# Last stage of a hybrid block: bias and residual adds on VectorE, four rounds per chunk instead of six

## The chip, the cores and the metric

The kernel runs on the 8 NeuronCores of one Trainium2 chip. The batch has 8 images and each core computes one of them with the same program; nothing passes between cores. The metric is the device time in microseconds (us) of the slowest core.

## The reference, cut to what matters

The model has two layers. Layer 0 is a group norm, a projection, a depthwise convolution, a state-space scan in four directions and a projection back. Layer 1 is attention without softmax and a feed-forward block whose products are rounded to 8-bit floats:

```python
t = to_tokens(x)                                   # 4096 tokens x 96 channels per image
t = t + attn(ln(t))                                # linear in the tokens, folded into one 97x192 matrix
t = t + ffn(ln(t))
# ffn: E5M2 = 8-bit float, F16 = half
def qlinear(x, W, b):
    y = F16(E5M2(x) @ E5M2(W).T)
    return F16(y + E5M2(b))
h = relu(qlinear(x, W1, b1))                       # 96 -> 384
y = qlinear(h, W2, b2)                             # 384 -> 96
```

The change concerns the last stage alone, which does the attention product, the second layer norm, the feed-forward block and the final sum. Its last two steps are `F16(y + b2)` and `t + that`.

## The kernel before

The program is a chain of four stages with a barrier between them. The last stage is the function `phase4` (from L1214). It is written by hand: each engine has one in-order list of instructions, and semaphores alone tie the lists together. A wait holds everything that stands behind it on the same engine.

The stage cuts the 4096 tokens into `NCH = 8` chunks of 512 tokens, each four blocks of 128 tokens. A chunk g goes through these steps, here with the tile that each writes:

- TensorE `attend`: tokens times the folded matrix, into `patt` (L1412). Left half and right half of a block are two terms of the residual. Its first half waits for room that chunk g-2 leaves, its second half for room that chunk g-1 leaves.
- ScalarE `split_att`: left terms to `x1b` (L1368).
- VectorE `residual`: right term times the scale plus `x1b`, gives `t2` (L1298), the token after attention. The trace calls the tile p_t.
- VectorE `statistics` and `aggregate`: `bst` (L1306), `mv` (L1314); ScalarE `deviation`: `sd` (L1374); VectorE `invert` and `normalise`: `rs` (L1320), `xh` (L1326).
- TensorE `transpose`: `pxt` (L1420); ScalarE `quantise`: `xq` (L1379), 8 bit.
- TensorE `hidden`: `phid` (L1427); ScalarE `hidden`: `y16` (L1384, p_y in the trace); VectorE `rectify`: `h16` (L1335, p_h), three instructions; VectorE `quantise_hidden`: `hq` (L1342), 8 bit.
- TensorE `result`: `pout` (L1436); ScalarE `result`: `o16` (L1389, p_o).
- GpSimd: `ob16 = o16 + b2` (L1284, p_ob) and `res = ob16 + t2` (L1287).
- The sync engine (SP) stores `res` in four transfers (L1274).

The order of work on VectorE, ScalarE and TensorE comes from a loop over rounds `i`. In one round each engine does different steps for different chunks. Before, a chunk is attended in round i-1, gets its residual in round i, is normalised in round i+1, transposed in i+2, goes through the hidden layer in i+3 and through the second product in i+5, and `LAST = 5` is the number of rounds after the eighth in which the pipe empties. Most tiles have two copies, indexed by `g % 2`; `h16`, `ob16`, `pxt`, `phid` and `pout` have one.

Of the kernel before, what the change touches and what calls it, by code (L numbers as in the profile page):

```python
# [8 lines left out]
ALU = mybir.AluOpType  # L9
# [19 lines left out]
NCH = L // CH  # L29
# [33 lines left out]
def need(engine, semaphore, count):  # L63

    if count > 0:
        engine.wait_ge(semaphore, count)  # L66
# [1143 lines left out]
def phase4(nc, late, ident, x1, rstd, att, out):  # L1210
# [1 line left out]

    LAST = 5
    ctx = ExitStack()
    with ctx:  # L1217
        sb, ps, sem = memory(nc, ctx)
# [2 lines left out]
        t2 = sb("p4_t2", [128, NCH, 4, C])  # L1221
# [9 lines left out]
        o16 = sb("p4_o16", [128, 2, 4, C], FP16)  # L1231
        ob16 = sb("p4_ob16", [128, 4, C], FP16)
        res = sb("p4_res", [128, 2, 4, C])
# [20 lines left out]
        o_done = sem("p4_o_done")  # L1254
# [10 lines left out]
        def chunk(e):  # L1265

            return 0 <= e < NCH

        @block.sync
        def _(sp):  # L1270
            for g in range(NCH):
                sp.wait_ge(res_done, g + 1)
                for b in range(4):
                    sp.dma_start(tokens[g // 2, g % 2, b], res[b * TB:(b + 1) * TB, g % 2, :, :].rearrange("p j c -> p (j c)")  # L1274
                                 ).then_inc(stored[g % 2], 16)
            for parity in range(2):
                sp.wait_ge(stored[parity], 64 * (NCH // 2))

        @block.gpsimd
        def _(pool):  # L1280
            for g in range(NCH):
                pool.wait_ge(o_done, g + 1)
                need(pool, res_done, g)
                nc.gpsimd.tensor_tensor(ob16[:, :, :], o16[:, g % 2, :, :], late["b2q"][:, :, :], ALU.add).then_inc(ob_done, 1)  # L1284
                pool.wait_ge(ob_done, g + 1)
                need(pool, stored[g % 2], 64 * (g // 2))
                nc.gpsimd.tensor_tensor(res[:, g % 2, :, :], ob16[:, :, :], t2[:, g, :, :], ALU.add).then_inc(res_done, 1)  # L1287

        @block.vector
        def _(dve):  # L1290
            nc.vector.memset(eps[:, :], 1e-5).then_inc(setup, 1)

            def residual(g):

                dve.wait_ge(xb_done, g + 1)
                for j in range(4):
                    right = att_bank(g, j)[:, (j % 2) * 2 * C + C:(j % 2) * 2 * C + 2 * C]
                    last = nc.vector.scalar_tensor_tensor(t2[:, g, j, :], right, rstd[:, g, j:j + 1],  # L1298
                                                          x1b[:, g % 2, j, :], ALU.mult, ALU.add)
                last.then_inc(t_done, 1)  # L1300

            def statistics(g):
                dve.wait_ge(t_done, g + 1)
                need(dve, mv_done, g)
                for j in range(4):
                    last = nc.vector.bn_stats(bst[:, j, :], t2[:, g, j, :])  # L1306
                last.then_inc(stats_done, 1)

            def aggregate(g):

                dve.wait_ge(stats_done, g + 1)
                need(dve, xh_done, g - 1)
                for j in range(4):
                    last = nc.vector.bn_aggr(mv[:, g % 2, j, :], bst[:, j, :])  # L1314
                last.then_inc(mv_done, 1)

            def invert(g):
                dve.wait_ge(sd_done, g + 1)
                need(dve, xh_done, g - 1)
                nc.vector.reciprocal(rs[:, g % 2, :], sd[:, g % 2, :]).then_inc(rs_done, 1)  # L1320

            def normalise(g):
                dve.wait_ge(rs_done, g + 1)
                need(dve, tr_mm, g - 1)
                for j in range(4):
                    last = nc.vector.tensor_scalar(xh[:, g % 2, j, :], t2[:, g, j, :], mv[:, g % 2, j, 0:1],  # L1326
                                                   rs[:, g % 2, j:j + 1], ALU.subtract, ALU.mult)
                last.then_inc(xh_done, 1)

            def rectify(g):  # L1330

                dve.wait_ge(y_done, g + 1)
                need(dve, hq_done, g)
                for m in range(3):
                    last = nc.vector.tensor_scalar(h16[:, m, :], y16[:, g % 2, m, :], late["b1q"][:, m:m + 1], 0.0,  # L1335
                                                   ALU.add, ALU.max)
                last.then_inc(h_done, 1)

            def quantise_hidden(g):
                dve.wait_ge(h_done, g + 1)  # L1340
                need(dve, out_mm, g - 1)
                nc.vector.tensor_copy(hq[:, g % 2, :, :], h16[:, :, :], saturate=False).then_inc(hq_done, 1)  # L1342

            for i in range(NCH + LAST):
                if chunk(i):
                    residual(i)
                if chunk(i - 1):
                    invert(i - 1)
                    normalise(i - 1)
                if chunk(i):  # L1350
                    statistics(i)
                if chunk(i - 3):
                    rectify(i - 3)
                if chunk(i):
                    aggregate(i)
                if chunk(i - 3):
                    quantise_hidden(i - 3)

        @block.scalar
        def _(act):  # L1360
            act.wait_ge(setup, 1)

            def split_att(g):
                act.wait_ge(att_mm, g + 1)
                need(act, t_done, g - 1)
                for j in (0, 2):
                    left = att_bank(g, j)[:, 0:4 * C].rearrange("p (j c) -> p j c", c=2 * C)[:, :, 0:C]
                    last = nc.scalar.activation(x1b[:, g % 2, j:j + 2, :], left, ACT.Copy)  # L1368
                last.then_inc(xb_done, 1)

            def deviation(g):
                act.wait_ge(mv_done, g + 1)
                need(act, rs_done, g - 1)
                nc.scalar.activation(sd[:, g % 2, :], mv[:, g % 2, :, 1], ACT.Sqrt, bias=eps[:, :]).then_inc(sd_done, 1)  # L1374

            def quantise(g):
                act.wait_ge(tr_mm, g + 1)
                need(act, hid_mm, g - 1)
                nc.scalar.activation(xq[:, g % 2, :], pxt[:, :], ACT.Copy, saturate=False).then_inc(xq_done, 1)  # L1379

            def hidden(g):
                act.wait_ge(hid_mm, g + 1)
                need(act, h_done, g - 1)
                nc.scalar.activation(y16[:, g % 2, :, :], phid[:, :, :], ACT.Copy).then_inc(y_done, 1)  # L1384

            def result(g):
                act.wait_ge(out_mm, g + 1)
                need(act, ob_done, g - 1)
                nc.scalar.activation(o16[:, g % 2, :, :], pout[:, 0:4 * C].rearrange("p (j c) -> p j c", c=C),  # L1389
                                     ACT.Copy).then_inc(o_done, 1)  # L1390

            split_att(0)
            for i in range(NCH + LAST):
                if chunk(i - 3):
                    hidden(i - 3)
                if chunk(i - 2):
                    quantise(i - 2)
                if chunk(i - 5):
                    result(i - 5)
                if chunk(i + 1):  # L1400
                    split_att(i + 1)
                if chunk(i):
                    deviation(i)

        @block.tensor
        def _(pe):
# [9 lines left out]
            def transpose(g):  # L1416
                pe.wait_ge(xh_done, g + 1)
                need(pe, xq_done, g)
                for j in range(4):
                    last = nc.tensor.transpose(pxt[:, j * 128:(j + 1) * 128], xh[:, g % 2, j, :], ident[:, :])  # L1420
                last.then_inc(tr_mm, 1)

            def hidden(g):
                pe.wait_ge(xq_done, g + 1)
                need(pe, y_done, g)
                for m in range(3):
                    last = nc.tensor.matmul(phid[:, m, :], late["w1q"][:, m * 128:(m + 1) * 128], xq[:, g % 2, :],  # L1427
                                            start=True, stop=True)
                last.then_inc(hid_mm, 1)
# [10 lines left out]
            attend(0)  # L1440
            for i in range(NCH + LAST):
                if chunk(i - 3):
                    hidden(i - 3)
                if chunk(i - 2):
                    transpose(i - 2)
                if chunk(i - 5):
                    result(i - 5)
                if chunk(i + 1):
                    attend(i + 1)


def build(nc, a, out):
# [84 lines left out]
```

## Time and profile before

| | |
|---|---|
| Time before, median of 3 runs | 1325.75 us (1323.43 to 1327.89) |
| The profiled execution's own time | 1323.28 us |
| Its span, slowest core (core 5) | 1321.5 us |
| Spans of all eight cores | 1315.5 to 1321.5 us |
| Last stage on core 5, first matmul of it to the end of the span | 1264.14 to 1321.5 us |
| TensorE busy over the span | 972.1 us |
| VectorE busy | 1106.0 us |
| ScalarE busy | 954.9 us |
| GpSimd busy | 1030.5 us |

The span runs from the first to the last instruction of a core; the time of an execution is 1.8 us more here. All times in traces below are counted from the start of the span of core 5. The last stage is short beside the rest, so it is read by itself and not by shares of the span.

### The profile page before, as it was taken

The page shows a single profiled execution, that of the slowest core. Times are in us where ns is not written, and L with a number is a line of the kernel's source. Part 1 is how long each engine was busy: PE and PEld are TensorE (multiplying, and loading weights), DVE is VectorE, ACT ScalarE, POOL GpSimd, SP SyncE. Part 2 cuts the span into 40 slices and gives each one's busy share as a digit, 9 for nine tenths or more (in the row PEclk, how much of TensorE's full clock was granted, in tenths as well). Part 3 has the DMA queues.
Part 4 walks back from the last instruction along what each step waited for, and adds up shares of the span by engine and source line. Part 5 has one row for each costly group of instructions (what it writes and reads, how often), then busy time and mean ns, then how long its engine had stood idle before and what let it go on. Part 6 is the DMA issues. An engine that isn't in the chain of part 4 may idle for free. (4 is left out here: it accounts for less than half of the span.)

```text
span 1321.5 us, 39432 instructions; the slowest of 8 cores (1315.5 to 1321.5 us)
## 1 busy us (share of the span) xinstructions
PE 972.1 (74%) x16950; PEld 730.9 (55%) x16950; DVE 1106.0 (84%) x984; ACT 954.9 (72%) x1368; POOL 1030.5 (78%) x364
## 2 busy tenths in 40 slices
PE   4985007777978776868777877878887878797875
PEld 1331006666766565656566665656666656673563
DVE  2890037899999999999999899999999999986877
ACT  3349016788978797978888888888887978785334
POOL 0000048999999999999999999999999999971404
PEclk9999558899889999989999899999898999898966
DMA  3128985647474756464667857666676676410001
GB/s 73 36 64 265 296 179 125 141 109 174 106 173 107 158 129 147 120 147 110 142 139 136 164 121 160 140 151 143 129 165 156 147 169 127 90 50 21 1 1 48
DMA packets 133460, 167.12 MB, mean 126 GB/s; under 512 B 99654, under 2 KB 101414, under 8 KB 132006
## 3 DMA queue, kind: packets, MB, share of 16 engines
q1 hardware_dynamic: 132422, 154.12, 52.6%
q10 hardware_dynamic: 864, 10.49, 2.5%
q8 instruction: 133, 2.18, 0.8%
q14 instruction: 41, 0.34, 0.1%
HBM read 132.56 MB, written 31.98 MB: 125 GB/s over the span
## 5 line engine op out<-in xcount | busy, mean ns | idle before, releaser
L730 POOL TENSOR_TENSOR u<-dtx,reps 128x2048 f32<-128x2048 f32 x192 | 873.5, 4566 | 13.8 <-DMA reps<-rows 13.7
L778 DVE TENSOR_TENSOR_SCAN arena<-dA,state,u 128x1024 f32<-128x1024 f32 x288 | 656.4, 2331 | 32.2 <-POOL u L730 27.7
L870 PE MATMUL pT<-ident,arena 128*128 128x128 f32 x3072 | 484.2, 305 | 148.0 <-ACT hT L809 73.4
L803 ACT ACTIVATE dA<-dt,Aneg 128x1024 f32<-128x1024 f32 x384 | 431.4, 1124 | 167.1 <-DVE arena L778 137.7
L870 PEld LDWEIGHTS pT<-ident,arena 128*128 128x128 f32 x3072 | 407.5, 197 | 214.3 <-ACT hT L809 98.8
L809 ACT ACTIVATE hT<-pT 128x512 f32<-128x512 f32 x768 | 418.0, 595 | 44.2 <-PE pT L870 43.2
L883 PE MATMUL ybank<-hT,arena 128*32 128x64 f32 x12288 | 280.1, 227 | 120.9 <-ACT hT L809 102.2
L883 PEld LDWEIGHTS ybank<-hT,arena 128*32 128x32 f32 x12288 | 201.2, 112 | 189.8 <-ACT hT L809 135.9
L778 DVE TENSOR_TENSOR_SCAN arena<-dA,u 128x1024 f32<-128x1024 f32 x96 | 214.1, 2273 | 67.0 <-POOL u L730 60.9
L719 POOL TENSOR_TENSOR dtx<-dt,x 128x1024 f32<-128x1024 f32 x48 | 113.6, 2366 | 171.6 <-DMA x<-xs 171.6
L760 DVE TENSOR_TENSOR arena<-pmask,ccol 128x512 f32<-128x512 f32 x128 | 80.7, 671 | 0.5 <-PE ybank L883 0.5
L1018 POOL TENSOR_TENSOR arena<-arena,p_aff 96x1024 f32<-96x1024 f32 x8 | 18.8, 2348 | 46.2 <-ACT p_aff L1144 46.2
L1284 POOL TENSOR_TENSOR p_ob<-p_o,b2q 128x384 f16<-128x384 f16 x8 | 7.9, 993 | 54.9 <-ACT p_o L1389 54.6
L430 PE MATMUL p_pconv<-p_early,p_diag 96*96 96x512 f32 x96 | 42.6, 595 | 4.9 <-ACT arena L333 4.9
L296 DVE SCALAR_TENSOR_TENSOR p_conv<-p_early,p_taps,p_conv 96x1024 f32<-96x1024 f32 x32 | 41.0, 1281 | 1.1
L782 DVE COPY pmask<-mask 128x32 f32<-128x32 f32 x1 | 0.2, 194 | 46.5 <-PEq L111 46.5
L430 PEld LDWEIGHTS p_pconv<-p_early,p_diag 96*96 96x96 f32 x96 | 15.2, 163 | 31.8 <-issue 31.8
L330 ACT ACTIVATE reps<-p_pconv,p_cbias 96x1024 f32<-96x1024 f32 x8 | 8.9, 1109 | 30.9 <-DVE p_pconv L296 30.9
L847 PE MATMUL ybank<-yprev,ident 128*128 128x512 f32 x48 | 28.1, 668 | 3.8 <-ACT yout L820 2.2
L857 PE MATMUL ybank<-d_diag,x 64*32 64x64 f32 x768 | 20.8, 264 | 6.4 <-issue 4.7
L857 PEld LDWEIGHTS ybank<-d_diag,x 64*32 64x32 f32 x768 | 18.6, 180 | 9.3 <-issue 6.0
L322 ACT ACTIVATE p_early<-p_pmix,p_in_bias 96x512 f32<-96x512 f32 x16 | 10.7, 685 | 17.0 <-PE p_pmix L419 17.0
(143 smaller groups left out, 545.6 us busy)
## 6 DMA issues: line engine op xcount, KB each, us to landing
reps<-rows SPq DMA_DIRECT2D x256, 256.0 KB, 7.5
dt<-dts SPq DMA_DIRECT2D x96, 256.0 KB, 5.0
x<-xs SPq DMA_DIRECT2D x96, 256.0 KB, 4.8
ytok<-yout SPq DMA_DIRECT2D x144, 64.0 KB, 3.5
dts<-arena ACTq DMA_DIRECT2D x4, 2048.0 KB, 28.8
yprev<-ytok SPq DMA_DIRECT2D x96, 64.0 KB, 4.0
xs<-reps SPq DMA_DIRECT2D x8, 384.0 KB, 3.0
xs<-arena SPq DMA_DIRECT2D x2, 1536.0 KB, 12.7
```

The lines of the kernel that those rows point to most:

```text
L296: nc.vector.scalar_tensor_tensor(result, window(t, c, tap, SR), taps[:, t, tap:tap + 1], source, ALU.mult, ALU.add).then_inc(tapped, 1)
L430: last = nc.tensor.matmul(pconv[0:HALF, j % 2, half * CH:(half + 1) * CH], diag[:, t, tap, :], window(t, 2 * c + half, tap, CR), start=(ta ...
L719: nc.gpsimd.tensor_tensor(dtx2[:, X % 2, :], dt2[:, X % DT_RING, :], x2[:, X % DT_RING, :], ALU.mult).then_inc(dtx_done[X % DB], 1)
L730: nc.gpsimd.tensor_tensor(u[:, P % UP, :, :], dtx2[:, X % 2, :].unsqueeze(1).broadcast_to([128, 2, SEG]), reps[:, rep_slot(step, j), :, :] ...
L760: nc.vector.tensor_tensor(D[:, g, part * PT:(part + 1) * PT, :, :], pmask[:, 0:TB].unsqueeze(1).unsqueeze(1).broadcast_to([128, PT, NI, TB ...
L778: nc.vector.tensor_tensor_scan(h[:, G % HQ, np, turn], dA[:, U % 2, turn], u[:, U // 2 % UP, U % 2, turn], state[:, col:col + 1] if step % ...
L803: nc.scalar.activation(dA[:, U % 2, :], dt2[:, X % DT_RING, :], ACT.Exp, scale=keep["Aneg"][:, col:col + 1]).then_inc(exp_done, 1)
L809: nc.scalar.activation(hT[:, n % HT_RING, :], pT[:, n % 2, :], ACT.Copy).then_inc(hT_done, 1)
L847: last = nc.tensor.matmul(ybank[:, :], keep["ident"][:, :], yprev[:, X % 2, :], start=True, stop=X < FINAL)
L857: last = nc.tensor.matmul(ybank[m * TB:(m + 1) * TB, b * DW:(b + 1) * DW], x2[0:DW, X % DT_RING, 4 * b + m:SEG:TB], keep["d_diag"][:, db, ...
L870: last = nc.tensor.transpose(pT[:, n % 2, m * 128:(m + 1) * 128], quad[:, 4 * b + m:NP * SEG:TB], keep["ident"][:, :])
L883: last = nc.tensor.matmul(ybank[m * TB:(m + 1) * TB, b * DW:(b + 1) * DW], D[:, g, b * 4 + m, ni, :], hT[:, n % HT_RING, m * 128 + ni * DW ...
```

## The change

GpSimd no longer works in the last stage. Its two additions stand in VectorE's list, the first between `aggregate` and `quantise_hidden` of a round, the second behind `quantise_hidden`. The round in which each step of a chunk is done also moves: transpose and hidden product in i+1, rectify and quantise in i+2, second product and both additions in i+3. `LAST` goes from 5 to 3. The lists of TensorE and ScalarE are reordered to suit.

```diff
@@ -1212,7 +1212,7 @@
 
 
 
-    LAST = 5
+    LAST = 3
     ctx = ExitStack()
     with ctx:
         sb, ps, sem = memory(nc, ctx)
@@ -1276,16 +1276,6 @@
             for parity in range(2):
                 sp.wait_ge(stored[parity], 64 * (NCH // 2))
 
-        @block.gpsimd
-        def _(pool):
-            for g in range(NCH):
-                pool.wait_ge(o_done, g + 1)
-                need(pool, res_done, g)
-                nc.gpsimd.tensor_tensor(ob16[:, :, :], o16[:, g % 2, :, :], late["b2q"][:, :, :], ALU.add).then_inc(ob_done, 1)
-                pool.wait_ge(ob_done, g + 1)
-                need(pool, stored[g % 2], 64 * (g // 2))
-                nc.gpsimd.tensor_tensor(res[:, g % 2, :, :], ob16[:, :, :], t2[:, g, :, :], ALU.add).then_inc(res_done, 1)
-
         @block.vector
         def _(dve):
             nc.vector.memset(eps[:, :], 1e-5).then_inc(setup, 1)
@@ -1340,6 +1330,16 @@
                 dve.wait_ge(h_done, g + 1)
                 need(dve, out_mm, g - 1)
                 nc.vector.tensor_copy(hq[:, g % 2, :, :], h16[:, :, :], saturate=False).then_inc(hq_done, 1)
+
+            def add_bias(g):
+                dve.wait_ge(o_done, g + 1)
+                need(dve, res_done, g)
+                nc.vector.tensor_tensor(ob16[:, :, :], o16[:, g % 2, :, :], late["b2q"][:, :, :], ALU.add).then_inc(ob_done, 1)
+
+            def add_residual(g):
+                dve.wait_ge(ob_done, g + 1)
+                need(dve, stored[g % 2], 64 * (g // 2))
+                nc.vector.tensor_tensor(res[:, g % 2, :, :], ob16[:, :, :], t2[:, g, :, :], ALU.add).then_inc(res_done, 1)
 
             for i in range(NCH + LAST):
                 if chunk(i):
@@ -1349,12 +1349,16 @@
                     normalise(i - 1)
                 if chunk(i):
                     statistics(i)
-                if chunk(i - 3):
-                    rectify(i - 3)
+                if chunk(i - 2):
+                    rectify(i - 2)
                 if chunk(i):
                     aggregate(i)
                 if chunk(i - 3):
-                    quantise_hidden(i - 3)
+                    add_bias(i - 3)
+                if chunk(i - 2):
+                    quantise_hidden(i - 2)
+                if chunk(i - 3):
+                    add_residual(i - 3)
 
         @block.scalar
         def _(act):
@@ -1392,13 +1396,13 @@
             split_att(0)
             for i in range(NCH + LAST):
                 if chunk(i - 3):
-                    hidden(i - 3)
+                    result(i - 3)
                 if chunk(i - 2):
-                    quantise(i - 2)
-                if chunk(i - 5):
-                    result(i - 5)
+                    hidden(i - 2)
                 if chunk(i + 1):
                     split_att(i + 1)
+                if chunk(i - 1):
+                    quantise(i - 1)
                 if chunk(i):
                     deviation(i)
 
@@ -1440,13 +1444,12 @@
             attend(0)
             for i in range(NCH + LAST):
                 if chunk(i - 3):
-                    hidden(i - 3)
-                if chunk(i - 2):
-                    transpose(i - 2)
-                if chunk(i - 5):
-                    result(i - 5)
+                    result(i - 3)
                 if chunk(i + 1):
                     attend(i + 1)
+                if chunk(i - 1):
+                    transpose(i - 1)
+                    hidden(i - 1)
 
 
 def build(nc, a, out):
```

On VectorE, in the middle of the stage, one full round stands like this before (p_t is the residual of the round's chunk, p_xh the chunk before, p_h and p_hq three chunks before):

```order
282 L1298 SCALAR_TENSOR_TENSOR p_t<-p_patt,rstd,p_x1b 128x96 x4
283 L1320 RECIPROCAL p_rs<-p_sd 128x4
284 L1326 TENSOR_SCALAR p_xh<-p_t,p_mv,p_rs 128x96 x4
285 L1306 BN_STATS p_bst<-p_t 128x6 x4
286 L1335 TENSOR_SCALAR p_h<-p_y,b1q 128x512 x3
287 L1314 BN_AGGR p_mv<-p_bst 128x2 x4
288 L1342 CAST p_hq<-p_h 128x1536
```

The same round on VectorE in the changed kernel (p_h and p_hq are now two chunks before p_t, p_ob and p_res three):

```order
277 L1288 SCALAR_TENSOR_TENSOR p_t<-p_patt,rstd,p_x1b 128x96 x4
278 L1310 RECIPROCAL p_rs<-p_sd 128x4
279 L1316 TENSOR_SCALAR p_xh<-p_t,p_mv,p_rs 128x96 x4
280 L1296 BN_STATS p_bst<-p_t 128x6 x4
281 L1325 TENSOR_SCALAR p_h<-p_y,b1q 128x512 x3
282 L1304 BN_AGGR p_mv<-p_bst 128x2 x4
283 L1337 TENSOR_TENSOR p_ob<-p_o,b2q 128x384
284 L1332 CAST p_hq<-p_h 128x1536
285 L1342 TENSOR_TENSOR p_res<-p_ob,p_t 128x384
```

Two instructions of 128x384 are added to each such round, and none is removed. The first p_h also stands one round earlier: before, three rounds of p_t come ahead of it; now two.

On TensorE, at the start of the stage, the list before reads (p_patt is attend, p_pxt transpose, p_phid hidden product, p_pout second product):

```order
739 L1420 MATMUL p_pxt<-ident,p_xh 96x128 x4
740 L1412 MATMUL p_patt<-att,x 128x192 x4
741 L1427 MATMUL p_phid<-p_xq,w1q 128x512 x3
742 L1420 MATMUL p_pxt<-ident,p_xh 96x128 x4
743 L1412 MATMUL p_patt<-att,x 128x192 x4
```

And in the changed kernel at the same place, from the end of the attend of chunk 2:

```order
738 L1416 MATMUL p_patt<-att,x 128x192 x4
739 L1424 MATMUL p_pxt<-ident,p_xh 96x128 x4
740 L1431 MATMUL p_phid<-p_xq,w1q 128x512 x3
741 L1440 MATMUL p_pout<-w2q,p_hq 128x96 x12
742 L1416 MATMUL p_patt<-att,x 128x192 x4
743 L1424 MATMUL p_pxt<-ident,p_xh 96x128 x4
744 L1431 MATMUL p_phid<-p_xq,w1q 128x512 x3
```

The hidden product now stands directly behind the transpose of the same chunk, with ScalarE's quantising between them in time, where before another chunk's attend stood between. The second product opens each round, ahead of attend.

## Rows read from the trace of the kernel before

**Rows 1.** The page's head and its first part: busy time of each engine.
```profile
span 1321.5 us, 39432 instructions; the slowest of 8 cores (1315.5 to 1321.5 us)
PE 972.1 (74%) x16950; PEld 730.9 (55%) x16950; DVE 1106.0 (84%) x984; ACT 954.9 (72%) x1368; POOL 1030.5 (78%) x364
```

**Rows 2.** Timeline of VectorE, last stage: start us, us, instruction [idle before].
```profile
1274.35 0.99 DVE L1298 SCALAR_TENSOR_TENSOR p_t<-p_patt,rstd,p_x1b 128x96 f32<-128x96 f32 x4
...
1277.50 0.96 DVE L1298 SCALAR_TENSOR_TENSOR p_t<-p_patt,rstd,p_x1b 128x96 f32<-128x96 f32 x4
...
1282.10 0.99 DVE L1298 SCALAR_TENSOR_TENSOR p_t<-p_patt,rstd,p_x1b 128x96 f32<-128x96 f32 x4
...
1283.20 1.05 DVE L1326 TENSOR_SCALAR p_xh<-p_t,p_mv,p_rs 128x96 f32<-128x96 f32 x4
...
1284.82 0.86 DVE L1335 TENSOR_SCALAR p_h<-p_y,b1q 128x512 f16<-128x512 f16 x3
1285.59 0.37 DVE L1314 BATCH_NORM_AGGREGATE p_mv<-p_bst 128x2 f32<-128x6 f32 x4
1285.88 0.93 DVE L1342 CAST p_hq<-p_h 128x1536 fp8e5<-128x1536 f16 x1
1286.73 0.98 DVE L1298 SCALAR_TENSOR_TENSOR p_t<-p_patt,rstd,p_x1b 128x96 f32<-128x96 f32 x4
...
1287.83 1.72 DVE L1326 TENSOR_SCALAR p_xh<-p_t,p_mv,p_rs 128x96 f32<-128x96 f32 x4
...
1292.21 0.98 DVE L1298 SCALAR_TENSOR_TENSOR p_t<-p_patt,rstd,p_x1b 128x96 f32<-128x96 f32 x4
...
1297.68 0.98 DVE L1298 SCALAR_TENSOR_TENSOR p_t<-p_patt,rstd,p_x1b 128x96 f32<-128x96 f32 x4
```

**Rows 3.** Timeline of all engines, last stage: GpSimd's additions, the first and the last.
```profile
1288.57 0.92 POOL L1284 TENSOR_TENSOR p_ob<-p_o,b2q 128x384 f16<-128x384 f16 x1 [42.47 <-ACT p_o L1389]
...
1317.14 0.91 POOL L1287 TENSOR_TENSOR p_res<-p_ob,p_t 128x384 f32<-128x384 f16 x1
```

**Rows 4.** The same timeline, TensorE and ScalarE steps of the feed-forward chain.
```profile
1268.77 2.93 PE L1412 MATMUL p_patt<-att,x 97*128 97x192 f32 x8 [0.45 <-DVE p_t L1298]
1273.52 1.06 PE L1420 MATMUL p_pxt<-ident,p_xh 128*96 128x128 f32 x4
1274.62 0.59 ACT L1379 ACTIVATE p_xq<-p_pxt 96x512 fp8e5<-96x512 f32 x1
1281.58 1.43 ACT L1384 ACTIVATE p_y<-p_phid 128x1536 f16<-128x1536 f32 x1
1282.91 0.58 ACT L1379 ACTIVATE p_xq<-p_pxt 96x512 fp8e5<-96x512 f32 x1
1283.89 0.81 PE L1427 MATMUL p_phid<-p_xq,w1q 96*128 96x512 fp8e5 x3
1284.54 0.60 PE L1420 MATMUL p_pxt<-ident,p_xh 128*96 128x128 f32 x4
1284.98 0.67 PE L1436 MATMUL p_pout<-w2q,p_hq 128*128 128x96 fp8e5 x12
1288.01 0.48 ACT L1389 ACTIVATE p_o<-p_pout 128x384 f16<-128x384 f32 x1
1304.59 1.46 PE L1427 MATMUL p_phid<-p_xq,w1q 96*128 96x512 fp8e5 x3 [1.99 <-ACT p_xq L1379]
1305.84 1.06 PE L1420 MATMUL p_pxt<-ident,p_xh 128*96 128x128 f32 x4
1306.69 1.17 PE L1436 MATMUL p_pout<-w2q,p_hq 128*128 128x96 fp8e5 x12
```

**Rows 5.** Busy time of each engine and granted TensorE clock, stretches of 4 us.
```profile
1276.00:1280.00 4.00, 3.53 (x20) 2.44 (x19) 3.93 (x23) 2.94 (x7) 0.00 (x0) 1.00 0.01 2
1300.00:1304.00 4.00, 2.05 (x16) 1.74 (x16) 3.96 (x17) 1.58 (x3) 1.34 (x2) 0.50 0.15 39
```

**Rows 6.** Timeline of VectorE in the scan stage: additions of two inputs.
```profile
704.31 1.26 DVE L760 TENSOR_TENSOR arena<-pmask,ccol 128x512 f32<-128x512 f32 x2
```

The columns of rows 5 are: stretch and its length; busy us of TensorE matmul, of its weight loads, of VectorE, ScalarE and GpSimd, each with its number of instructions; the granted clock as a share of 2.4 GHz; the busy share of the DMA engines; GB/s.

## The prediction, written before the changed kernel ran

> **What bounds the kernel now.** I read the page's head first [rows 1]: the span is 1321.5 us, and VectorE with 1106.0 us and GpSimd with 1030.5 us carry most of it. Nearly all of that is the scan stage, which the change leaves alone. So the question is only how long the last stage lasts. Its list begins on core 5 at 1264.14 us, and what can be won is bounded by about 57 us.
>
> Second, the timeline of VectorE in that stage [rows 2]. The residual of a chunk opens each round, so the distances of its rows are the lengths of the rounds. Chunks 2 and 3 are 3.15 us apart (1274.35, 1277.50), rounds without the hidden layer. The round from 1282.10 to 1286.73 has all of VectorE's work of before and takes 4.63 us; the next from 1286.73 to 1292.21 takes 5.48 us and the one to 1297.68 takes 5.47 us. No row in them shows idle time: VectorE is the bound of every round with the hidden layer. What grew by 0.84 us is the normalising: 1.05 us at 1283.20, 1.72 us at 1287.83. At 1288.57 GpSimd had begun its first addition [rows 3], and the fourth piece of the normalising waited for its end. So GpSimd's additions of 0.92 us each are not free before: they hold VectorE.
>
> Third, the steps of the feed-forward chain [rows 4], in which TensorE's rows exist at two clocks. The granted clock is 1.00 at 1276 to 1280 us and 0.50 at 1300 to 1304 us [rows 5], that is 2.4 and 1.2 GHz. The hidden product takes 0.81 us at the upper level and 1.46 us at the lower, the transpose 0.60 and 1.06, the second product 0.67 and 1.17. The drain, after the last residual at 1297.68, lasts until GpSimd's last addition ends at 1317.14 + 0.91 = 1318.05 us [rows 3], 20.37 us. The rest to 1321.5 us, 3.45 us, is the storing of the last chunk.
>
> **The change part by part.** One price is missing in the trace: VectorE's two additions of 128x384. *Second addition*, f32 out of f16 and f32: the nearest row is the addition of two f32 inputs of 512 elements [rows 6]. Two take 1.26 us there; with the 0.67 us of one they stand 0.59 us apart. By elements 384/512 of that is 0.44; I take 0.46 us of VectorE's list and 0.54 us until it is done. *First addition*, all f16: the upper end is the same 0.46 us. The lower end is the rectifying in f16, three of 512 elements at 0.26 us spacing (0.77 us from 1284.82 to 1285.59) [rows 2]. I take 0.26 us (0.35 until done), because the type is that of this row and 512 elements of it already pass in 0.26 us, and keep 0.46 for the range.
>
> The Trainium skill, page "VectorE: DVE Perf Modes", section on the perf-mode tier table, has tensor_tensor at twice the rate with 16-bit data and at the single rate with f32. By it the first addition would stream 192 cycles and the second 384 cycles of the page's 0.96 GHz, 0.20 and 0.40 us of stream, an estimate; the sum would then be 0.06 us lower per addition than mine. No row of the kernel before shows a two-input f16 instruction on VectorE.
>
> *Full rounds.* A round now takes 4.63 us, as the round that GpSimd did not disturb, plus 0.26 plus 0.46: **5.35 us**, against 5.47 before. The lock that is removed (0.84) and the work that is added (0.72) are nearly equal. There are more such rounds, though: the hidden layer begins a round earlier on VectorE, so rounds 2 to 7 have it and rounds 3 to 7 have the additions; before, rounds 3 and 4 ran at 4.6 us.
>
> *Round 2* (residual of chunk 2 at 1274.35, unchanged up to there). The first rectifying now stands in it, and needs transpose, quantise, hidden product and the ScalarE copy of chunk 0, back to back. The transpose ends at 1273.52 + 1.06 = 1274.58; the quantise starts 0.04 later, at 1274.62, and ends at 1275.21 [rows 4]. I use this 0.04 for every step from engine to engine. The hidden product then runs at the lower clock, since the trace has the upper only from about 1276: 1275.25 + 1.46 = 1276.71. The copy takes 1.43: 1278.18. The rectifying starts at 1278.22. Before, VectorE was through with the whole round at 1277.50, and by the 0.29 us of the aggregate with all but that at 1277.21, so a new wait of about 1 us appears. Then rectify, aggregate and quantise take 1.91 us (1284.82 to 1286.73). The residual of chunk 3 starts at 1280.13, against 1277.50: **+2.63**.
>
> *Rounds 3 to 6.* Does the chain feed VectorE in time? ScalarE's copy for a round comes behind its `result`, and that behind the second product, which starts when the quantising of the round before is done. Counted from the residual of the round, the quantising ends at -0.38 (0.93 until done, less 0.85 and 0.46 of list). Then 0.04 + 0.67, 0.04 + 0.38 (ScalarE starts its next instruction 0.10 before the end of one: 1281.58 + 1.43 against 1282.91), and 1.43: the copy ends at 2.18, or at 2.68 with the second product at the lower clock. VectorE asks for it at 2.72 (1284.82 less 1282.10). It holds, with 0.5 us to spare at the upper clock and nothing at the lower. In round 3, which no second addition precedes, 0.08 is to spare. So the residual of chunk 7 starts at 1280.13 + 4 x 5.35 = 1301.53, against 1297.68: **+3.85**.
>
> *Drain.* It falls to a bare chain, since VectorE has little else left. From the residual of chunk 7: normalised chunk 6 ready at 0.90 + 0.20 + 1.05 = 2.15; transpose (lower clock, as the trace has it there) to 3.25; quantise to 3.87; hidden product 3.91, and the next product starts 1.25 behind it (1304.59 to 1305.84), 5.16; second product of chunk 5, 1.17, to 6.33; `result` copy 0.38 of list, the copy of chunk 6 from 6.75 to 8.18; rectify 0.77 and first addition 0.26, then quantise 0.93, from 8.22 to 10.18; second product 0.67 (the trace has the upper clock again from 1309.5) to 10.89; copy and the copy of chunk 7, 0.04 + 0.38 + 1.43, to 12.74; rectify, addition, quantise to 14.74; second product to 15.45; copy 0.48 to 15.97; both additions, 0.08 + 0.35 + 0.04 + 0.54, to 16.98. That is 3.39 us shorter than 20.37, for two rounds fewer and no GpSimd in line: **-3.39**. The storing behind it is unchanged.
>
> **Sum:** +3.85 - 3.39 = **+0.46 us** on the stage. The profiled execution would go from 1323.28 to 1323.7 us. The median of the three runs, 1325.75, is 2.47 above that execution; I put the change on it: **1326.2 us**. About 0.3%, 4 us, is what a measurement of this kernel can tell from no change, and a change of the sum of that size would be a fourteenth of the stage.
>
> **The rivals.**
>
> *Faster: the shallow pipe costs nothing.* Two rounds go, and the shortest round in the rows is 3.15 us (1274.35 to 1277.50). If the new wait of round 2 were hidden and the early rectifying fell into gaps of VectorE, the gain would be 6.3 for the rounds and 2.5 for three locks of 0.84, less 0.72 in five rounds, or -5.2 us: 1320.5. Against it: no row of [rows 2] has idle time before it, so there is no gap in which the work could hide. A weaker form has TensorE at the upper clock throughout: -0.65 in round 2 and, in the drain, -0.46, -0.55 and -0.50 for transpose, hidden and second product, -2.2 together, which gives 1324.1 and counts as no change. Chance of a gain above 4 us: **0.11**.
>
> *Slower: TensorE falls to the lower clock in the full rounds and becomes the bound.* Second product 1.17, both halves of attend 2.93, transpose 1.06 and hidden product 1.46 [rows 4] are 6.62, less about 0.2 of overlap at each of five joints, plus 0.66 in which the hidden product waits for ScalarE's quantising behind the transpose: 6.3 us against a round of 5.35. It decides once a round's TensorE list passes 5.35. Four such rounds cost +3.8 and the two second products in the drain +1.0: with the 0.46, +5.3 us, 1331.0. For it: the clock already fell to 0.50 at 1300 [rows 5], and the new list makes TensorE wait between transpose and hidden product. Against it: TensorE's work is now spread over the round rather than bunched. The Trainium skill, "TensorE: Matmul & The Clock Gate", "HAM oscillation", has the clock fall when TensorE idles between bursts; the trace agrees as far as the stretch at 0.50 goes, where TensorE is busy 2.05 of 4 us. Chance: **0.10**.
>
> *No change by dear additions.* If the first addition costs 0.46 too and the clock is as before, each full round is 5.55 and the chain of the drain 0.6 longer: +1.9 us, 1327.7. If the additions were cheaper, as the page has it, 1325.6. Both lie inside no change, which holds **0.79** in all.
>
> **Numbers.** 1326.2 us. The range reaches from near the first rival to the second, 1321 to 1331, which also takes in that medians of three runs of one kernel lie within 1323.43 to 1327.89.
>
> **What the profile would show.** Right: residuals in rounds 3 to 7 spaced by 5.3 to 5.6 us, normalising at 1.05 us in every round, one wait of about 1 us ahead of the first rectifying, TensorE's hidden product there at 1.46 us, two additions of about 0.35 and 0.54 us, and 17 us from the last residual to the last addition. Wrong: rounds below 5.2 or above 6 us, rectifying that waits for ScalarE in the middle rounds, or a difference outside the last stage.

## The result, and the profile after

The changed kernel takes 1332.26 us (median of 20 runs, 1327.9 to 1341.42), the kernel before 1326.59 us (median of 20, 1322.53 to 1332.03). The ratio is 1.0043, interval 1.0031 to 1.0055: slower, where no change was forecast, and the median lies above the range of 1321 to 1331. The chances had put 0.10 on slower.

The head of the profile after, for its slowest core, answers to [rows 1]:

```profile
span 1329.1 us, 39432 instructions; the slowest of 8 cores (1321.8 to 1329.1 us)
PE 983.1 (74%) x16950; PEld 736.3 (55%) x16950; DVE 1107.5 (83%) x1000; ACT 952.8 (72%) x1368; POOL 1014.0 (76%) x348
```

GpSimd has 16 instructions fewer and VectorE 16 more. As before, I read the last stage by itself and on core 5, whose stage begins at 1263.50 us here and at 1264.17 us before. The timeline of VectorE on core 5 answers to [rows 2] (start, us, instruction, idle before it):

```profile
1273.68 0.99 DVE L1288 SCALAR_TENSOR_TENSOR p_t<-p_patt,rstd,p_x1b 128x96 f32<-128x96 f32 x4
...
1277.58 0.88 DVE L1325 TENSOR_SCALAR p_h<-p_y,b1q 128x512 f16<-128x512 f16 x3 [0.91 <-ACT p_y L1388]
...
1278.66 0.93 DVE L1332 CAST p_hq<-p_h 128x1536 fp8e5<-128x1536 f16 x1
1279.50 0.99 DVE L1288 SCALAR_TENSOR_TENSOR p_t<-p_patt,rstd,p_x1b 128x96 f32<-128x96 f32 x4
...
1283.24 0.88 DVE L1325 TENSOR_SCALAR p_h<-p_y,b1q 128x512 f16<-128x512 f16 x3 [0.94 <-ACT p_y L1388]
...
1284.33 0.53 DVE L1337 TENSOR_TENSOR p_ob<-p_o,b2q 128x384 f16<-128x384 f16 x1
...
1285.64 0.55 DVE L1342 TENSOR_TENSOR p_res<-p_ob,p_t 128x384 f32<-128x384 f16 x1
1286.11 0.98 DVE L1288 SCALAR_TENSOR_TENSOR p_t<-p_patt,rstd,p_x1b 128x96 f32<-128x96 f32 x4
...
1287.21 1.05 DVE L1316 TENSOR_SCALAR p_xh<-p_t,p_mv,p_rs 128x96 f32<-128x96 f32 x4
...
1291.67 0.99 DVE L1288 SCALAR_TENSOR_TENSOR p_t<-p_patt,rstd,p_x1b 128x96 f32<-128x96 f32 x4
...
1302.81 0.99 DVE L1288 SCALAR_TENSOR_TENSOR p_t<-p_patt,rstd,p_x1b 128x96 f32<-128x96 f32 x4
...
1316.43 0.88 DVE L1325 TENSOR_SCALAR p_h<-p_y,b1q 128x512 f16<-128x512 f16 x3 [2.63 <-ACT p_y L1388]
...
1320.99 0.56 DVE L1342 TENSOR_TENSOR p_res<-p_ob,p_t 128x384 f32<-128x384 f16 x1
```

Round 2 takes 5.82 us (1273.68 to 1279.50), with a wait of 0.91 us ahead of the first rectifying, where about 1 us was forecast. Round 3 takes 6.61 us, with a second wait of 0.94 us that was not forecast. The full rounds after it take 5.56 us, and normalising is 1.05 us in every round: GpSimd's lock is gone. The first addition takes 0.53 us. From the last residual to the end of the last addition are 18.74 us.

TensorE and ScalarE on core 5, answering to [rows 4], first around round 3 and then in the drain:

```profile
1274.60 1.46 PE L1431 MATMUL p_phid<-p_xq,w1q 96*128 96x512 fp8e5 x3 [0.69 <-ACT p_xq L1383]
1275.85 2.77 PE L1416 MATMUL p_patt<-att,x 97*128 97x192 f32 x8
...
1278.41 0.91 PE L1424 MATMUL p_pxt<-ident,p_xh 128*96 128x128 f32 x4
...
1280.01 0.82 PE L1431 MATMUL p_phid<-p_xq,w1q 96*128 96x512 fp8e5 x3 [0.69 <-ACT p_xq L1383]
...
1280.67 0.68 PE L1440 MATMUL p_pout<-w2q,p_hq 128*128 128x96 fp8e5 x12
...
1281.38 0.49 ACT L1393 ACTIVATE p_o<-p_pout 128x384 f16<-128x384 f32 x1 [1.24 <-PE p_pout L1440]
...
1281.77 1.44 ACT L1388 ACTIVATE p_y<-p_phid 128x1536 f16<-128x1536 f32 x1
...
1308.05 1.17 PE L1440 MATMUL p_pout<-w2q,p_hq 128*128 128x96 fp8e5 x12
...
1313.38 1.14 PE L1440 MATMUL p_pout<-w2q,p_hq 128*128 128x96 fp8e5 x12 [0.31 <-DVE p_hq L1332]
...
1318.70 1.14 PE L1440 MATMUL p_pout<-w2q,p_hq 128*128 128x96 fp8e5 x12 [4.17 <-DVE p_hq L1332]
```

In round 3 the hidden copy of chunk 1 could have started when its product was done, at 1280.01 + 0.82 = 1280.83. It starts at 1281.77, because `result` of chunk 0 stands ahead of it on ScalarE and waits for the second product, which itself stands behind the hidden product on TensorE. The busy times of core 5 by stretch, which answer to [rows 5]:

```profile
1276.00:1280.00 4.00, 3.33 (x13) 2.91 (x11) 3.09 (x16) 2.64 (x5) 0.00 (x0) 0.62 0.00 0
...
1308.00:1312.00 4.00, 2.69 (x18) 1.73 (x18) 2.48 (x10) 2.31 (x3) 0.00 (x0) 0.50 0.18 49
1312.00:1316.00 4.00, 2.22 (x15) 1.08 (x13) 1.80 (x3) 1.44 (x2) 0.00 (x0) 0.50 0.14 37
```

The upper clock comes later in the stage than before. Read in stretches of half a microsecond, the granted clock on core 5 rises 15.5 us after the stage's start, and before it rose after 11.9 us: 3.7 us later. On the eight cores it is 15.3 to 16.0 us, against 11.4 to 12.2 before. The drain runs at 0.50 to its end, on every core.

In the kernel before, the length of the stage repeats almost to the tenth from core to core, though the time of the whole kernel does not: its cores reach the stage up to 6 us apart, those of e1 up to 14. So I give for each kernel below the stage on all eight cores, from VectorE's first instruction of it (the memset of `eps`) to the end of the last addition, and to the end of the span, both worked out from the timeline of each core. They tell apart what the ratio can't:

| kernel | to last addition, us | to end of span, us | round 3, us | drain, us | ratio to before |
|---|---|---|---|---|---|
| before | 53.9 | 57.3 | 4.6 | 20.4 | 1 |
| changed | 57.9 to 58.2 | 61.4 to 61.7 | 6.5 to 6.8 | 18.7 to 18.8 | 1.0043 (1.0031 to 1.0055) |
| e1 new order, GpSimd adds | 57.8 to 59.5 | 61.2 to 62.9 | 5.7 to 6.2 | 19.8 to 21.2 | 1.0040 (1.0023 to 1.0058) |
| e2 old order, VectorE adds | 52.0 to 52.6 | 55.5 to 56.1 | 4.6 | 18.2 to 18.9 | 0.9984 (0.9968 to 1.0000) |
| e3 changed, f16 bias | 56.0 to 57.8 | 59.4 to 61.2 | 6.2 to 6.6 | 17.7 to 19.2 | 1.0015 (0.9993 to 1.0037) |
| e4 changed, busy TensorE | 57.4 to 59.0 | 60.7 to 62.5 | 6.3 to 6.8 | 18.0 to 19.0 | 1.0023 (1.0003 to 1.0043) |
| e6 changed, hidden copy first | 55.0 to 55.3 | 58.4 to 58.8 | 5.6 to 5.9 | 16.8 | 1.0009 (0.9990 to 1.0029) |
| e8 e6 with f16 bias | 53.6 to 53.9 | 57.1 to 57.4 | 5.4 to 5.7 | 16.2 | 0.9987 (0.9972 to 1.0002) |
| e7 changed, busy start | 57.9 to 58.9 | 61.3 to 62.3 | 6.3 to 6.7 | 18.7 to 18.8 | 1.0024 (1.0010 to 1.0039) |
| e5 e2 with f16 bias, 4 res | 49.8 to 50.3 | 54.8 to 55.2 | 4.6 | 16.5 to 16.8 | 0.9974 (0.9954 to 0.9994) |
| e9 changed, again | 58.0 to 59.0 | 61.4 to 62.4 | 6.2 to 6.7 | 18.7 to 19.8 | 1.0032 (1.0005 to 1.0058) |
| e10 e5 with split stores | 49.8 to 50.7 | 52.9 to 53.6 | 4.6 | 16.5 to 17.5 | 0.9953 (0.9933 to 0.9973) |

### The profile page after: what moved, and what is told of

The parts are those of the page before. It is cut to its first block and busy times, and to the rows that moved or that the text cites. A ratio compares the mean times of both kernels' runs of the same rounds, so it can differ in the third digit from the quotient of the medians.

```text
span 1329.1 us, 39432 instructions; the slowest of 8 cores (1321.8 to 1329.1 us)
## 1 busy us (share of the span) xinstructions
PE 983.1 (74%) x16950; PEld 736.3 (55%) x16950; DVE 1107.5 (83%) x1000; ACT 952.8 (72%) x1368; POOL 1014.0 (76%) x348
## 3 DMA queue, kind: packets, MB, share of 16 engines
q1 hardware_dynamic: 132422, 154.12, 55.3%
## 5 line engine op out<-in xcount | busy, mean ns | idle before, releaser
L730 POOL TENSOR_TENSOR u<-dtx,reps 128x2048 f32<-128x2048 f32 x192 | 879.9, 4658 | 17.2 <-DMA reps<-rows 14.9
L809 ACT ACTIVATE hT<-pT 128x512 f32<-128x512 f32 x768 | 418.6, 597 | 63.8 <-PE pT L870 62.9
L883 PEld LDWEIGHTS ybank<-hT,arena 128*32 128x32 f32 x12288 | 204.8, 114 | 194.2 <-ACT hT L809 119.5
L719 POOL TENSOR_TENSOR dtx<-dt,x 128x1024 f32<-128x1024 f32 x48 | 118.1, 2461 | 169.9 <-DMA x<-xs 169.9
L1018 POOL TENSOR_TENSOR arena<-arena,p_aff 96x1024 f32<-96x1024 f32 x8 | 18.8, 2346 | 47.8 <-ACT p_aff L1144 47.8
L738 POOL COPY state<-arena 128x4 f32<-128x4 f32 x94 | 26.0, 276 | 0.0
```

What stands on the lines that cost most here:

```text
L719: nc.gpsimd.tensor_tensor(dtx2[:, X % 2, :], dt2[:, X % DT_RING, :], x2[:, X % DT_RING, :], ALU.mult).then_inc(dtx_done[X % DB], 1)
L730: nc.gpsimd.tensor_tensor(u[:, P % UP, :, :], dtx2[:, X % 2, :].unsqueeze(1).broadcast_to([128, 2, SEG]), reps[:, rep_slot(step, j), :, :] ...
L809: nc.scalar.activation(hT[:, n % HT_RING, :], pT[:, n % 2, :], ACT.Copy).then_inc(hT_done, 1)
L883: last = nc.tensor.matmul(ybank[m * TB:(m + 1) * TB, b * DW:(b + 1) * DW], D[:, g, b * 4 + m, ni, :], hT[:, n % HT_RING, m * 128 + ni * DW ...
```

## The experiments

### e1: the new order alone

The edit is shown against the changed kernel, and cut: the bodies of the two steps move with them.

```diff
-                if chunk(i - 3):
-                    add_bias(i - 3)
...
-                if chunk(i - 3):
-                    add_residual(i - 3)
...
+        @block.gpsimd
+        def _(pool):
+            for g in range(NCH):
+                pool.wait_ge(o_done, g + 1)
```

> The changed order of rounds (four per chunk) alone: the two additions stay on GpSimd, as before. Lengths are from VectorE's first instruction of the last stage to the end of the last addition: 53.9 us before, 58.0 us in the changed kernel. Theory A, the reordering is what costs (the chain transpose to rectify now lies inside a round, and the drain is a bare chain) and the additions on VectorE are a gain or near nothing: 58 to 61 us here, so no faster than the changed kernel, time ratio to before 1.003 to 1.006, and the first rectifying again waits about 0.9 us. Rival B, the work added to VectorE is what costs: about 54 us here, ratio 1.000.

The stage to the last addition is 57.8 to 59.5 us, the ratio 1.0040. Theory A stands: the order costs, 3.9 us or more against the 53.9 before, with the additions where they were. What the additions on VectorE give within the new order is small: the mean over the cores is 58.8 us here and 58.1 us in the changed kernel, and two cores of e1, at 57.8 and 57.9 us, are no longer than it. VectorE's timeline of core 5 shows the lock again:

```profile
1294.63 1.81 DVE L1326 TENSOR_SCALAR p_xh<-p_t,p_mv,p_rs 128x96 f32<-128x96 f32 x4
```

and on GpSimd's timeline the addition that falls into it:

```profile
1295.41 0.96 POOL L1284 TENSOR_TENSOR p_ob<-p_o,b2q 128x384 f16<-128x384 f16 x1 [3.61 <-ACT p_o L1389]
```

The normalising takes 1.05 us alone and 1.81 here. What I had not expected: with GpSimd's additions round 3 was shorter than in the changed kernel, 5.7 to 6.2 us, since VectorE had no additions in it. The Trainium skill, page "SBUF — State Buffer", section "SBUF: two separate sides", describes the port pair of VectorE and GpSimd as a lock held for a whole instruction. This row agrees: the excess, 0.76 us, is most of one addition of 0.96.

### e2: the move of the additions alone

The edit is shown against the kernel before, and cut: GpSimd's block is gone, and VectorE has `add_bias` and `add_residual` as in the change.

```diff
+                if chunk(i - 5):
+                    add_bias(i - 5)
                 if chunk(i - 3):
                     quantise_hidden(i - 3)
+                if chunk(i - 5):
+                    add_residual(i - 5)
```

> The move of the additions alone: order of rounds as before (six per chunk, five rounds of drain), both additions on VectorE around the quantising of a round. Theory A: the lock of 0.84 us in a round goes, 0.44 + 0.46 us come, full rounds 5.5 to 5.6 us but only three of them have additions, and GpSimd's line in the drain goes: 51 to 52.5 us against 53.9, ratio 0.998 to 0.999. Rival B: 55 us or more, ratio 1.001 or above.

52.0 to 52.6 us to the last addition, against 53.9: faster by 1.3 to 1.9 us, as theory A had it. Full rounds are 5.56 us against 5.47, so VectorE's rounds gain nothing; the drain does, 18.2 to 18.9 us against 20.4. The ratio, 0.9984 with 1.0000 at the edge of its interval, agrees. The end of the list on core 5 had a wait that I had not expected:

```profile
1322.62 0.56 DVE L1337 TENSOR_TENSOR p_ob<-p_o,b2q 128x384 f16<-128x384 f16 x1
1324.34 0.56 DVE L1342 TENSOR_TENSOR p_res<-p_ob,p_t 128x384 f32<-128x384 f16 x1 [1.16 <-DMA out<-p_res]
```

The last addition waits 1.16 us until the store of chunk 5 has left its copy of `res`.

### e3: the bias in f16

```diff
-        "b2q": sb("b2q", [128, 4, C]),
+        "b2q": sb("b2q", [128, 4, C], FP16),
```

> The changed kernel with the bias tile b2q held in f16 instead of f32 (the values are 8-bit floats, so the sums are the same numbers); nothing else. If the 0.53 us of the first addition comes from its one f32 operand, it falls to 0.33 to 0.36 us, a full round from 5.56 to 5.36 us, and the stage from 58.0 to about 56.4 us (five rounds and three additions on the drain's chain, 0.2 us each). If two-input instructions pass one element per cycle whatever their type, the row stays at 0.53 us and the stage at 58.0 us.

```profile
1287.70 0.33 DVE L1337 TENSOR_TENSOR p_ob<-p_o,b2q 128x384 f16<-128x384 f16 x1
```

The first addition falls from 0.53 to 0.33 us and the full round to 5.36 us. I had taken the addition for all f16, because the row of [rows 3] shows one input's type, the f16 of `o16`; the bias tile is allocated with the default type, f32. The stage is 56.0 to 56.6 us on six cores and 57.7 to 57.8 on two. On those two (cores 1 and 2) the drain is 19.2 us instead of 17.7 to 17.9. They ran it at the lower clock throughout, with the hidden products of chunks 5 to 7 at 1.46 us and all second products at 1.14; the others had the upper clock in a part of it, four of them with the second product of chunk 6 at 0.68 to 0.69 us. So in one program, with the same instructions, the drain differs by 1.5 us between cores together with TensorE's clock. The Trainium skill, "VectorE: DVE Perf Modes", section on the perf-mode tier table, has tensor_tensor at the double rate with 16-bit data and at the single rate with f32. This pair of runs agrees: 0.53 us with one f32 input, 0.33 with none.

### e4: TensorE kept busy, above all in the drain

```diff
+            def busy(n, bank):
+                for _ in range(n):
+                    nc.tensor.transpose(bank[:, 0:128], ident[:, :], ident[:, :])
...
+                if drain and i < NCH + LAST - 1:
+                    busy({NCH - 1: 3, NCH: 5, NCH + 1: 12}[i], patt[:, 0, :])
```

> The changed kernel with extra 128x128 transposes of the identity on TensorE, into banks nobody reads then: two ahead of the first hidden product, and some 30 in the drain, where TensorE waits. They compute nothing that is used. If the lower TensorE clock makes the drain 18.75 us long where 17.0 was forecast, the granted clock stays at 1.0 there, second product 0.67 us instead of 1.14 to 1.17 and hidden product 0.82 instead of 1.46, and the drain falls to 16.2 to 17 us, the stage to 55.5 to 56.5 us. If the drain is long for another reason, it stays at 18.5 us or above with the clock at 1.0.

More transposes stand where the cut is: four ahead of the transpose of chunk 6, two behind it, two behind the transpose of chunk 7, and two ahead of the first hidden product.

The drain of 16.2 to 17 us was not reached; it is 18.0 us on core 5 and 18.4 to 19.0 on the others. Yet on six cores (all but 1 and 6) the clock was 1.00 in the later drain, and both last second products took 0.68 us. Core 5:

```profile
1309.00:1313.00 4.00, 3.38 (x32) 2.60 (x32) 2.36 (x6) 1.46 (x3) 0.00 (x0) 1.00 0.09 24
1313.00:1317.00 4.00, 0.68 (x12) 0.54 (x12) 2.69 (x6) 0.97 (x2) 0.00 (x0) 1.00 0.09 25
```

The sizes tell why so little came of it. The two products save 0.92 us, 0.46 each. But the added transposes stand in TensorE's list too: the second product of chunk 5, from which the rest of the drain hangs, begins 5.24 us after the last residual in the changed kernel, 5.38 us on core 5 of e4 and 5.88 us on its core 3. From 18.74 us, less 0.92, plus 0.14 or 0.64, come 17.96 and 18.46; measured are 17.98 and 18.44 us. So the lower clock in the last two second products is worth 0.9 us of the drain, and not the whole difference.

### e6 and e8: the hidden copy ahead of result on ScalarE

```diff
-                if chunk(i - 3):
-                    result(i - 3)
                 if chunk(i - 2):
                     hidden(i - 2)
+                if chunk(i - 3):
+                    result(i - 3)
```

> The changed kernel with two steps of ScalarE's round swapped: the copy of the hidden product (hidden) now stands ahead of the copy of the second product (result). Theory A, the rectifying is late because its copy queues behind result, which waits for the second product and so for the quantising of the round before: round 3 falls from 6.5 to 6.8 us to about 5.6 us, each of the two chunks in the drain saves the 1 to 1.2 us by which the second product and its copy held the hidden copy, first instruction to last addition falls from 58.0 to 55 us, ratio to before about 1.001. Rival C, the lower TensorE clock makes the hidden product itself late: round 3 stays above 6.2 us and the sum at 57 us or more.

> The same swap and the bias tile in f16. If the two effects are separate they add: 55 us less 0.2 us for each of about seven additions on the path, 53.5 us, ratio 0.999 to 1.001. If VectorE is not the bound once the swap is made, the f16 bias is worth less than 1 us here.

e6 came out at 55.0 to 55.3 us to the last addition against 58: theory A, and the rival, by which the clock alone would have held round 3 above 6.2 us, is refuted. ScalarE's timeline of core 5 shows the two steps in their new order:

```profile
1279.32 1.45 ACT L1388 ACTIVATE p_y<-p_phid 128x1536 f16<-128x1536 f32 x1 [0.73 <-PE p_phid L1431]
1280.66 0.48 ACT L1393 ACTIVATE p_o<-p_pout 128x384 f16<-128x384 f32 x1
```

The copy now starts when its product is done, 17.14 us after the stage's start at 1262.18; in the changed kernel it was 18.27 (1281.77 less 1263.50). Round 3 is 5.6 to 5.9 us, and the drain 16.8 us on every core, though its last second products still take 1.14 to 1.17 us on core 5. e8 adds the f16 bias: 53.6 to 53.9 us, 1.4 less, where 1.5 was expected. The new order with both mends is as fast to the last addition as the kernel before, with a time not told apart from it.

### e7: TensorE kept busy at the start

```diff
+                    if j == 2 and g in (1, 2):
+                        busy(1)
...
                     transpose(i - 1)
+                    if i == 1:
+                        busy(2)
                     hidden(i - 1)
```

> The changed kernel with four extra 128x128 transposes of the identity in TensorE's first rounds, one in each wait for a residual and two ahead of the first hidden product; their output is overwritten. If the clock rises 2.5 us later than before because TensorE now waits between transpose and hidden product, the rise comes back to about 12 us after the stage's start and round 3 to 5.6 us, the sum to 57 us. If not, round 3 stays at 6.5 to 6.8 us.

Round 3 is 6.3 to 6.7 us: the theory that the filled waits bring the clock's rise back falls. The rise comes 14.9 to 15.7 us after the stage's start; in e9, which has no added transposes, it comes after 14.8 to 15.7 us. (The 2.5 us in the expectation should be 3.7, as read above.) On core 5 attend after the first hidden product still takes 2.70 us at the lower clock:

```profile
1278.09 2.70 PE L1422 MATMUL p_patt<-att,x 97*128 97x192 f32 x8
```

What sets the moment of the rise stays open. But its moment goes with the length of round 3, as the cores of e9, the changed kernel again, show: with the rise at 14.8 us (core 2) round 3 takes 6.24 us, at 15.3 (core 1) 6.48 us, at 15.7 (core 6) 6.69 us. A rise that is a microsecond later goes with a round that is about half a microsecond longer. The order on ScalarE is the other part of the cause: with the rise at 15.9 us round 3 takes 6.76 us on core 3 of the changed kernel and 5.86 us on core 7 of e6.

### e5 and e10: the best version

```diff
-        res = sb("p4_res", [128, 2, 4, C])
+        res = sb("p4_res", [128, 4, 4, C])
...
+            for g in range(NCH - 2, NCH):
+                act.wait_ge(res_done, g + 1)
+                for b in range(2, 4):
+                    act.dma_start(tokens[g // 2, g % 2, b], res[b * TB:(b + 1) * TB, g % 4, :, :].rearrange("p j c -> p (j c)")
```

The first pair of lines is e5's, on top of e2 and the f16 bias, with one semaphore for each copy of `res` in place of two; the rest is e10's, in which SP issues only the first two stores of the last two chunks.

> The best version by what is known: order of rounds as before, additions on VectorE, bias in f16, and four copies of res in place of two, since with two copies the last addition waited 1.16 us for the store of the chunk two before it. Rounds with additions 5.36 us instead of 5.57, the drain without that wait: 52.2 to 52.5 us fall to 50.3 to 51.3 us, the time ratio to before 0.997 to 0.998. If the wait only moves to SP's queue of stores, first instruction to last addition falls but the end of the stage stays at 55.6 to 56.0 us.

> The version with the order of before, additions on VectorE, f16 bias and four copies of res; and half of the stores of the last two chunks are issued by ScalarE instead of SP. In that version the last addition ended at 49.8 to 50.3 us but the stage took 4.7 to 5.0 us more, against 3.4 before, because SP issues a store every 0.42 us and had the four of the chunk ahead in its queue. Expected: last addition where it was, the rest 3.0 to 3.5 us instead of 4.8, the stage about 53.3 us, ratio to before 0.996 to 0.9975. If the rest stays at 4.7 us, the landing and not the issuing of the stores holds it.

In e5 the last addition ends at 49.8 to 50.3 us, 2.2 us earlier than in e2, but the stage ends only 1 us earlier: the storing behind it takes 4.7 to 5.0 us instead of 3.5. The view of the store's line (L1274) on core 5 of e5 has the issues on SP at 418 ns each, in the median:

```profile
L1274 SPq DMA_DIRECT2D out<-p_res x32: 314/418/432, 1292.9 to 1317.6; - x32
```

Four of them are 1.7 us, and the last two additions end 1.3 us apart (1313.07 and 1314.40 start them), so the last chunk's stores queue behind the ones before. With half of them issued by ScalarE, e10, what follows the last addition falls to 2.9 to 3.2 us and the stage to 52.9 to 53.6 us. Its time is 1321.86 us, ratio 0.9953 (0.9933 to 0.9973): it is faster than the kernel before, and so than the changed one, which is slower than that.

### e9: the changed kernel again

No edit: the kernel of the change, timed beside the kernel before once more.

> The changed kernel once more, to tell apart where the part of its loss lies that the last stage doesn't hold. The stage is 57.3 us before and 61.4 to 61.6 us in the changed kernel, 4.2 us or 0.32 % of 1327 us; measured was 0.43 %. If all of the loss is in the last stage, the ratio's interval holds 1.0031 and the mean start of the last stage over cores and runs is that of the kernel before within 1 us. If something ahead of the last stage is slower too, the ratio is 1.004 or above again and the last stage begins 1.5 us later on the mean.

The ratio is 1.0032 (1.0005 to 1.0058), and the mean start of the last stage, worked out as the mean span over cores and runs less the stage, is 1263.6 us against 1263.9 us for the kernel before. The same difference is within 0.6 us for e1 to e8. So nothing ahead of the last stage is seen to be slower. The 4.2 us of the stage are a ratio of 1.0032, which both intervals hold, the first (1.0031 to 1.0055) near its edge.

## Why the prediction was wrong

**The lock and its release** were right in sum: 0.84 us of a full round was GpSimd's, and normalising is 1.05 us in every round after. One reading was off: the normalising grew by 0.67 us (1.05 to 1.72), not by 0.84. The other 0.17 us is the rectifying behind it, 0.86 us in the free round and 1.03 us beside GpSimd's second addition:

```profile
1290.12 1.03 DVE L1335 TENSOR_SCALAR p_h<-p_y,b1q 128x512 f16<-128x512 f16 x3
```

**Round 2** was right: +2.67 us against +2.63 forecast (5.82 and 3.15 us).

**The first addition** was mis-sized: 0.44 us of VectorE's list instead of 0.26, from the f32 bias that I had not read. That is 0.2 us in each of rounds 3 to 6, and three times in the drain's chain, 1.4 us together. The upper bound, 0.46, held it; e3 shows it by the type alone.

**"Does the chain feed VectorE in time?"** failed in round 3. The step counted the hidden copy from the end of the quantising of the round before, through the second product and `result`. It left out what stands ahead of that second product on TensorE: the attend of chunk 3 at the lower clock (2.77 us), the transpose and the hidden product of chunk 1. So the second product started at 1280.67 rather than 0.04 us behind the quantising (1278.66 + 0.93), and the copy waited for it behind `result`. VectorE stood for 0.94 us. The step also took the upper clock for round 3, as the trace before had it by then, and the clock rose 3.7 us later in the stage. With the attend at 1.77 us and the transpose at 0.64, as later in this trace, TensorE would have been ready 1.3 us earlier, ahead of the quantising's end: an estimate from these rows. The wait needed both, the late clock and `result` ahead of the copy; e6 takes away the second and with it nearly all of the wait. In rounds 4 to 6 of the changed kernel the answer "it holds" was right, but with nothing to spare at the lower clock: cores 1 and 5 in e7, and one core each in e4 and e9, have one round of 6.65 us instead of 5.56.

**The drain** was forecast at 16.98 us and is 18.74. Its chain was the right one; the sizes were off. On core 5 of the changed kernel 0.94 us are the two second products at the lower clock (1.14 instead of 0.67), 0.6 us the three first additions, and 0.2 the rest. The upper clock was a misreading as well as a guess: in the trace before it stood at 1.00 only from 1310.2 to 1313.6, and its own last second product ran at the lower level:

```profile
1314.30 1.14 PE L1436 MATMUL p_pout<-w2q,p_hq 128*128 128x96 fp8e5 x12 [2.09 <-DVE p_hq L1342]
```

e6 shows what the chain itself held: 2.0 us, in that `result` stood ahead of each hidden copy. I had written both steps into the sum one after the other and had not asked whether that order was a need.

**The sum.** +0.46 was forecast and +4.2 is measured in the stage: 0.04 in round 2, 1.26 in round 3, 0.65 in rounds 4 to 6 and 1.76 in the drain were missed, 3.7 together. The remaining 1.5 us of the 5.67 between the medians is nothing that a run places: e9 finds it neither in the stage nor ahead of it, and the interval of the ratio holds 4.2 us.

**The rivals.** The slower one was put on a lower clock in the full rounds, with TensorE as the bound of rounds 4 to 7. In the changed kernel's trace that did not come; rounds 4 to 6 stay VectorE's at 5.56 us, and only single rounds of e4, e7 and e9 went that way. The clock had its part where there was no slack, in round 3 and the drain. So that the rival's 1331.0 us lies near the measured 1332.26 is luck.

## What to carry to other kernels

A shorter software pipeline moves chains that ran beside each other into one round. Count for each hop what stands ahead of it on its own engine, at the clock that the engine has there, and ask of every pair of neighbours in an in-order list whether the first has to be first: one swap on ScalarE was worth 2.9 us, more than the whole move of the additions (1.3 to 1.9 us in e2). Where an instruction moves to another engine, read the types of all its inputs from their allocation, since a row names one.

## What the runs showed that I had not expected

- TensorE's clock differs from core to core within one run of one program: the drain of e3 is 17.7 us on some cores and 19.2 us on others, with the second product of chunk 6 at 0.68 and 1.14 us.
- Issuing a store from SP takes 418 ns of its queue, so four stores of 48 KB each in a row hold the queue longer than VectorE's two last additions are apart; it costs 1.3 to 1.6 us at the end of the kernel once the compute is fast enough, and splitting the issue over two engines gives it back.
- Extra transposes in TensorE's waits did not bring the clock's rise forward at the start of the stage (e7), while in e4 the clock stood at 1.00 for a part of the later drain on all eight cores, and in the changed kernel at 0.50 on all eight. The drain of e3 had the upper clock back on four cores without them, so that the transposes brought it back is likely and not shown.
